# Loads of x in eight pieces, stores of h issued by POOL, routing behind later tiles, and result rows loaded by SP

## Chip, cores and metric

The kernel runs on one core of one Trainium2 chip. The metric is device time in microseconds of one execution. Engines: PE (TensorE), DVE (VectorE), ACT (ScalarE), POOL (GpSimd) and SP (SyncE), which here only issues transfers.

## The reference

```python
def cond(x, conditions, weights):                      # x: 32 x 64 x 512, weights: 200 x 64 x 64
    return einsum('bct,bcd->bdt', x, weights[conditions])
def ffn(x, rms_weight, router_w, w_gate, w_up, w_down, sw_gate, sw_up, sw_down):
    h = rmsnorm(x, rms_weight).reshape(2048, 512)
    probs = softmax(h @ router_w)                      # 8 experts
    topv, topi = top_k(probs, 2); topv = topv / sum(topv)
    g, u = h @ w_gate[e], h @ w_up[e]                  # 512 -> 256, for each expert e
    moe = sum over the 2 chosen e: topv * ((silu(g) * u) @ w_down[e])
    shared = (silu(h @ sw_gate) * (h @ sw_up)) @ sw_down
    return moe + shared
out = x + ffn(cond(x, itok, cond_weights), ...)
```

## The kernel before

The 2048 rows are 16 tiles of 128, handled in 8 pairs in front. For each pair POOL gathers the condition weights (L481), DVE puts them on the diagonals of `bd` (L630), PE multiplies x with them in f32 (`condition`, L1059), ACT squares and sums (`square`, L914), POOL makes the norm factor (`norm_factors`, L490 and L492), and ACT and DVE write the normalised row as two f16 halves, high (`normalise`, L920) and low (`h_low`, L635). Six PSUM banks take turns. SP transposes each finished tile (`turn_h`, L382) into `hT`, PE multiplies it with the router (`route`, L1068), and SP stores all pairs of h to DRAM (`store_h`, L387), since routed rows are gathered from there. Meanwhile the shared expert's weights are measured (`weight_sums` L931, `down_max` L643, `fold` L1163, `spread` L1168), scaled, and split in high and low halves on ACT (L937, L943) and DVE (L685, L694).

Then come N = 55 tile steps t. Steps 0 to 7 take tiles 0 to 7 through the shared expert, steps 8 to 46 take 39 tiles of routed rows through their experts, steps 47 to 54 take tiles 8 to 15 through the shared expert. At step t PE runs `gate_up(t)` (12 matmuls, L1091), `down(t-2)` (6, L1119) and `transpose_a(t-1)` (L1103); ACT the silu, the scaling of a, its high half (L967) and `take_y(t-2)` (L978); DVE `gated(t)` (L821 to L833) and the low half (`a_low`, L838). Every engine runs its own list in the order in which the loops write it, and waits on semaphores.

Routing sits between these steps: on DVE `choose` (L730 to L744, the two best experts of a row), `order_experts` (L749 to L757), `place_slots`, `mark_steps`, `mark_rows` (L793, one-hot rows), `slot_tables`, `step_tables`; on PE `ranks` and `invert` (L1141); on POOL `mark_tokens` (L546); on ACT the exp of the margin (L1019), which needs another activation table. With the order known SP loads expert 1, 2, 3 (`load_expert`, L375 to L377), later ones three steps after another has left its stage buffer. The functions `sums_at`, `fold_at`, `high_at` and `down_low_at` give the step at which each part of an expert's preparation is issued.

For a routed step POOL gathers its 128 rows of h (`gather`, L531, four steps ahead), SP transposes them (`turn_rows`, L401), and POOL scatters the result y to `y_rows` (L538). For tiles 0 to 7 POOL adds x to y (`add_x`, L524) and SP stores the sum (`store_base`, L406); `load_sums` (L417) brings it back with x near the end. In the tail both result rows of a token are loaded (`load_y`, L1006, issued by ACT); on even tiles ACT scales the second row (L1012), POOL adds the pair (`pair_up`, L552) and DVE does one operation (L861), on odd tiles DVE does two (L859, L861); SP stores the output (L449).

Of the kernel before, what the change touches and what calls it, by code (L numbers as in the profile page):

```python
# [28 lines left out]
def adaln_moe_kernel(nc, x, cond, cond_w, rms_w, router_w, w_gate, w_up, w_down, s_gate, s_up, s_down, out):  # L29
# [31 lines left out]
    with ExitStack() as ctx:  # L61
# [139 lines left out]
        x_loaded = [sem(f"x_loaded{g}") for g in range(3)]  # L201
# [72 lines left out]

        def need(n):

            return R0 + LEAST * (n - 1)

        def sums_at(n, m):

            return (3, 5)[n - 1] + m * (n - 1) if n < 3 else need(n) - 9 + m

        def fold_at(n):

            return (4, 7)[n - 1] if n < 3 else need(n) - 6

        def high_at(n, c):

            return (5 if n == 1 else need(n) - 4) + (c + 1) // 2
# [5 lines left out]
        def on_pool(i):  # L295

            return i % 2 == 0
# [54 lines left out]
        def _(sp):  # L352
# [4 lines left out]
            def load_x(g, lo, hi):  # L357
                sp.dma_start(x_all[:, lo:hi, :], x_tiles[:, lo:hi, :]).then_inc(x_loaded[g], 16)

            def load_shared():  # L360
                sp.dma_start(stage[:, 0, 0:DC * F], s_gate.rearrange("(p c) f -> p (c f)", c=DC)).then_inc(stage_loaded[0], 16)
                sp.dma_start(stage[:, 0, DC * F:GU], s_up.rearrange("(p c) f -> p (c f)", c=DC)).then_inc(stage_loaded[0], 16)
                sp.dma_start(stage[:, 0, GU:WE], s_down.rearrange("(p c) d -> p (c d)", c=FC)).then_inc(stage_loaded[0], 16)
# [19 lines left out]

            def store_h(b):

                source = h_early[:, 2 * b:2 * b + 2, :] if 2 * b < HE else h[:, 2 * b - HE:2 * b - HE + 2, :]
                sp.dma_start(h_rows[b * 2 * P:(b + 1) * 2 * P, :].rearrange("(i p) t -> p i t", p=P), source  # L387
                             ).then_inc(early_stored if 2 * b < HE else h_stored, 16)
# [42 lines left out]
            for t in range(N):  # L431
                if t == 1:
# [3 lines left out]
                    load_expert(3)  # L436
                if R0 <= t + 3 < N:
                    turn_rows(t + 3)
# [6 lines left out]
                if 0 <= t - 3 < R0:  # L445
                    store_base(t - 3)
            for i in range(NT):
# [45 lines left out]

# [733 lines left out]
```

## Time and profile before

| | us |
|---|---|
| median of 3 runs | 359.33 (356.13 to 360.33) |
| profiled execution | 357.28 |
| its span | 355.5 |
| busy: PE, DVE, ACT, POOL | 275.3, 221.4, 174.4, 133.8 |
| PE clock, mean share of full speed | 0.916 |

The span is the part of the execution that the trace covers. Engines work side by side, so their busy times overlap. A chain of waits follows the last instruction back to whatever released each one.

### The profile page before, as it was taken

The numbers are of one execution on the slowest core, as the hardware profiler recorded it, in microseconds if no ns is written. First come the engines' busy times: TensorE is split into PE (matmuls) and PEld (weight loads), VectorE is DVE, ScalarE is ACT, GpSimd is POOL, SyncE is SP. The second block draws the span as 40 slices with busy tenths as digits, with TensorE's granted clock in tenths as the row PEclk, the third lists the DMA queues.
The fourth block names the chain that finished last, engine by engine and source line by source line (L and its number), as shares of the span: only waits on it lengthen the run. The fifth ranks groups of instructions, "written<-read, shape, count | busy, mean of one in ns | idle before, by whom it ended". The sixth has DMA issues, their size and how long they took to land.

```text
span 355.5 us, 5544 instructions
## 1 busy us (share of the span) xinstructions
PE 275.3 (77%) x1418; PEld 135.7 (38%) x1418; DVE 221.4 (62%) x658; ACT 174.4 (49%) x354; POOL 133.8 (38%) x145
## 2 busy tenths in 40 slices
PE   1738739595776886989898999999999889999300
PEld 0214334243332342545453454545554445455100
DVE  3335676976471775767776778776533333456897
ACT  1347671154453554767766677656443444334500
POOL 4585410212343442435352445445554312102630
PEclk9978956988988998999999899999999999999965
DMA  6696989880652278998989799977698994499745
GB/s 215 227 311 129 151 151 376 302 360 32 148 148 69 62 207 214 206 246 198 317 168 292 129 287 227 179 176 185 184 208 255 240 294 109 89 352 386 300 167 216
DMA packets 91821, 75.65 MB, mean 213 GB/s; under 512 B 70666, under 2 KB 70666, under 8 KB 91792
## 3 DMA queue, kind: packets, MB, share of 16 engines
q1 hardware_dynamic: 80688, 49.59, 55.0%
q0 software_dynamic: 6752, 17.31, 17.4%
q10 hardware_dynamic: 4352, 8.39, 6.5%
q8 instruction: 14, 0.23, 0.3%
q14 instruction: 15, 0.12, 0.1%
HBM read 41.72 MB, written 20.71 MB: 176 GB/s over the span
## 4 chain that ended last, share of the span: by engine, by line
PE 35%; DMA 23%; issue 14%; DVE 12%; POOL 6%; ACT 5%; SPq 4%; ACTq 0%; DVEq 0%; POOLq 0%
PE pG L1091 19%; PE pY L1119 10%; DMA stage<-in_L_ffn_w_down_dram 8%; DMA ring<-ring 6%; DMA cw<-in_L_cond_weights_dram,cond_idx 4%; DMA ring<-h_rows,from_rows 3%; PE pC L1059 2%; DVE stage L859 2%; SPq L401 2%; DVE stage L861 2%; POOL y L524 2%; POOL ring L531 2%; PE pT L1103 2%; POOL cw L481 1%; SPq L371 1%
## 5 line engine op out<-in xcount | busy, mean ns | idle before, releaser
L1091 PE MATMUL pG<-W,ring 128*128 (+1 forms) x564 | 131.6, 384 | 5.9 <-DMA ring<-ring 2.9
L1119 PE MATMUL pY<-W,aT 128*128 (+1 forms) x330 | 86.1, 400 | 21.7 <-DVE aT L838 20.9
L1091 PEld LDWEIGHTS pG<-W,ring 128*128 128x128 f16 x564 | 56.2, 100 | 64.0 <-issue 9.6
L538 POOL DMA_INDIRECT y_rows<-y,to_rows x39 | 39.5, 1013 | 95.8 <-ACT y L978 94.0
L1119 PEld LDWEIGHTS pY<-W,aT 128*128 128x128 f16 x330 | 32.1, 101 | 63.0 <-issue 18.8
L838 DVE TENSOR_TENSOR aT<-pT,aT 128x256 f16<-128x256 f32 x55 | 23.3, 424 | 51.5 <-ACT aT L967 51.2
L978 ACT ACTIVATE y<-pY,y_scale 128x512 f32<-128x512 f32 x47 | 32.1, 684 | 41.1 <-PE pY L1119 40.0
L531 POOL DMA_INDIRECT ring<-h_rows,from_rows x39 | 44.1, 1130 | 17.1 <-issue 10.6
L821 DVE SCALAR_TENSOR_TENSOR a<-pG,h,silu 128x256 f32<-128x256 f32 x39 | 18.8, 482 | 28.7 <-ACT silu L953 28.6
L960 ACT ACTIVATE a_scaled<-a,r 128x256 f32<-128x256 f32 x55 | 27.6, 501 | 18.5 <-DVE r L828 17.9
L953 ACT ACTIVATE silu<-pG,h 128x256 f32<-128x256 f32 x39 | 18.3, 470 | 34.0 <-PE pG L1091 34.0
L937 ACT ACTIVATE W<-stage,row_scl 128x512 f16<-128x512 f32 x36 | 25.6, 716 | 6.4 <-DVE row_scl L670 6.4
L685 DVE SCALAR_TENSOR_TENSOR W<-stage,row_scl,W 128x512 f16<-128x512 f32 x36 | 26.2, 752 | 2.4 <-ACT W L937 2.4
L1103 PEld LDWEIGHTS pT<-ident,a_scaled 128*128 128x128 f32 x110 | 21.9, 199 | 8.9 <-issue 1.9
L1091 PE MATMUL pG<-W 128*128 128x512 f16 x96 | 24.8, 412 | 0.0
L931 ACT ACTIVATE W<-stage 128x1024 f16<-128x1024 f32 x18 | 19.0, 1053 | 11.4 <-DMA stage<-in_L_ffn_w_down_dram 11.4
L824 DVE TENSOR_REDUCE amax<-a 128x1 f32<-128x256 f32 x55 | 23.1, 420 | 1.9
L1103 PE MATMUL pT<-ident,a_scaled 128*128 128x128 f32 x110 | 22.4, 287 | 0.0
L524 POOL TENSOR_TENSOR y<-y,W 128x512 f32<-128x512 f32 x8 | 10.1, 1262 | 29.6 <-ACT y L978 29.5
L967 ACT ACTIVATE aT<-pT 128x256 f16<-128x256 f32 x55 | 20.2, 368 | 1.6 <-PE pT L1103 1.6
L552 POOL TENSOR_TENSOR W<-W 128x512 f32<-128x512 f32 x8 | 11.8, 1491 | 23.1 <-ACT W L1012 23.1
L953 ACT ACTIVATE silu<-pG,unscale 128x256 f32<-128x256 f32 x16 | 7.6, 472 | 21.8 <-PE pG L1091 21.8
(175 smaller groups left out, 289.2 us busy)
## 6 DMA issues: line engine op xcount, KB each, us to landing
W<-y_rows ACTq DMA_DIRECT2D x16, 512.0 KB, 6.5
stage<-in_L_ffn_w_gate_dram SPq DMA_DIRECT2D x8, 512.0 KB, 4.1
stage<-in_L_ffn_w_up_dram SPq DMA_DIRECT2D x8, 512.0 KB, 5.3
stage<-in_L_ffn_w_down_dram SPq DMA_DIRECT2D x8, 512.0 KB, 7.2
out_dram<-stage SPq DMA_DIRECT2D x16, 256.0 KB, 2.0
h_rows<-W SPq DMA_DIRECT2D x5, 512.0 KB, 6.0
W<-in_x_dram SPq DMA_DIRECT2D x2, 1024.0 KB, 6.6
W<-in_x_dram SPq DMA_DIRECT2D x1, 2048.0 KB, 11.5
```

The lines of the kernel that those rows point to most:

```text
L531: g_.indirect_dma_start(out=rows[:, s, :], out_offset=None, in_=h_rows, in_offset=IndirectOffsetOnAxis(ap=from_rows[:, t - R0:t - R0 + 1], ...
L538: g_.indirect_dma_start(out=y_rows, out_offset=IndirectOffsetOnAxis(ap=to_rows[:, t - R0:t - R0 + 1], axis=0), in_=y[:, t % RING, :], in_o ...
L685: ins = v.scalar_tensor_tensor(gu_chunk(W[:, n, 1, 0:GU], c), gu_chunk(stage[:, n % ST, 0:GU], c), row_scl[:, n % 2, c:c + 1], gu_chunk(W[ ...
L824: v.tensor_reduce(amax[:, k:k + 1], a[:, k, :], AX.X, ALU.max, apply_absolute_value=True).then_inc(row_scales, 1)
L838: v.tensor_tensor(aT[:, t % 2, 1, :], a_bank(t), aT[:, t % 2, 0, :], ALU.subtract).then_inc(alo_ready, 1)
L937: sc.activation(gu_chunk(W[:, n, 0, 0:GU], c), gu_chunk(stage[:, n % ST, 0:GU], c), ACT.Copy, scale=row_scl[:, n % 2, c:c + 1]).then_inc(g ...
L953: sc.activation(silu[:, k, :], pG[k][:, 0:F], ACT.Silu, scale=gate_scale(t)).then_inc(silu_ready, 1)
L960: sc.activation(a_scaled[:, t % 2, :], a[:, t % 2, :], ACT.Copy, scale=r[:, t:t + 1]).then_inc(as_ready, 1)
L978: sc.activation(y[:, s, :], pY[t % 2][:, :], ACT.Copy, scale=y_scale[:, t:t + 1]).then_inc(y_ready, 1)
L1091: ins = t_.matmul(pG[t % 2][:, :].rearrange("p (m f) -> p m f", m=2), rows_of(t)[:, u * DC + c, :], gu_chunk(W[:, e, w, 0:GU], c), start=( ...
L1103: ins = t_.transpose(a_bank(t)[:, c * P:(c + 1) * P], chunks[:, c, :], ident[:, :])
L1119: ins = t_.matmul(pY[t % 2][:, :], aT[:, t % 2, u, c * P:(c + 1) * P], W[:, e, w, GU + c * D:GU + (c + 1) * D], start=(c == 0 and m == 0), ...
```

## The change

SP loads x in eight pieces of two tiles with a semaphore each, the three shared weight matrices between them with a semaphore each, and waits between the issues for pieces that it has issued earlier. The stores of h move from SP, where they stood behind the last transpose of h, to POOL, one behind the norm factors of each pair from the third on. PE lays the router products of tiles 12 to 15 behind `gate_up(0)` and behind step 1, and `ranks` behind step 2; on DVE `choose` moves to step 1, ordering to step 2, the one-hot rows to steps 3 and 4. The shared weights are prepared one to three pairs earlier, and the measuring, folding and first scaling of expert 1 stand one step later. POOL's `add_x(t)` stands at step t+2 instead of t+3. The result rows are loaded by SP, 4 at step 50, 4 at step 51 and 8 behind the loop. Twelve tiles (0 to 11) are paired on POOL instead of the eight even ones, ACT scales three tiles a step from step 51, and DVE combines two tiles a step from step 52.

```diff
-            load_x(0, 0, 4)
-            load_x(1, 4, 8)
-            sp.wait_ge(cw_loaded[1], 32)
-            load_shared()
-            load_x(2, 8, NT)
+            load_x(0)
+            load_x(1)
+            load_shared(0)
+            sp.wait_ge(x_loaded[0], 16)
+            load_shared(1)
+            sp.wait_ge(x_loaded[1], 16)
+            load_x(2)
+            sp.wait_ge(shared_loaded[0], 16)
+            load_x(3)
+            sp.wait_ge(shared_loaded[1], 16)
+            load_shared(2)
+            for b in range(4, NP):
+                sp.wait_ge(x_loaded[b - 2], 16)
+                load_x(b)
             for i in range(NT):
                 turn_h(i)
-            for b in range(HE // 2, NP):
-                store_h(b)
-            for b in range(HE // 2):
-                store_h(b)
...
+                if R1 + 3 <= t < R1 + 5:
+                    for i in range(4 * (t - R1 - 3), 4 * (t - R1 - 2)):
+                        load_y(i)
                 if R0 <= t + 3 < N:
                     turn_rows(t + 3)
...
# POOL
             for b in range(NP):
                 norm_factors(b)
                 if b + 3 < NP:
                     gather_cond(b + 3)
                 if b >= 4:
                     constants(b - 4)
+                if b >= 2:
+                    store_h(b - 2)
+            store_h(NP - 2)
+            store_h(NP - 1)
...
-            mark_tokens()
-            for t in range(R1 + 3):
-                if 0 <= t - 3 < R0:
-                    add_x(t - 3)
+            for t in range(2, R1 + 3):
+                if t == 3:
+                    mark_tokens()
+                if 0 <= t - 2 < R0:
+                    add_x(t - 2)
# DVE
-            choose()
             for t in range(N + 2):
                 if t < N:
                     gated(t)
-                if t == 0:
-                    order_experts()
-                    place_slots()
-                    mark_steps()
...
                 if 1 <= t <= N:
                     a_low(t - 1)
                 if t == 1:
+                    choose()
+                if t == 2:
+                    order_experts()
+                    place_slots()
+                    mark_steps()
...
-                if t >= R1 + 6:
-                    combine(t - R1 - 6)
+                if t >= R1 + 5:
+                    combine(2 * (t - R1 - 5))
+                    combine(2 * (t - R1 - 5) + 1)
# ACT
+                if t >= R1 + 4:
+                    for i in range(3 * (t - R1 - 4), min(3 * (t - R1 - 3), 12)):
+                        scale_second(i)
# PE
+                if t < 2:
+                    route_pair(6 + t)
+                if t == 2:
+                    ranks()
```

DVE where the front ends and the tile steps begin; `h<-pY` is the last pair's low half, L685 and L694 (L722 and L731 after) the shared expert's low halves, L730 ff. (L768 ff.) `choose`, L821 (L859) the gating of a tile. Before:

```order
L685 SCALAR_TENSOR_TENSOR W<-stage,row_scl,W 128x2x256 x2
L694 SCALAR_TENSOR_TENSOR W<-stage,scl,W 128x1024
L730 TENSOR_SCALAR logits<-pL,router_unscale 128x128
L731 TENSOR_REDUCE red<-logits 128x16
L732 TENSOR_TENSOR cw<-logits,red 128x128
L733 SCALAR_TENSOR_TENSOR cw<-cw,prefer 128x128
L734 TENSOR_REDUCE red<-cw 128x16
L735 TENSOR_TENSOR chosen<-prefer,red 128x128
L736 SCALAR_TENSOR_TENSOR cw<-chosen,cw 128x128
L737 TENSOR_REDUCE margin<-cw 128x16
L740 TENSOR_TENSOR cw<-cw,margin 128x128
L741 SCALAR_TENSOR_TENSOR cw<-cw,prefer 128x128
```

After:

```order
L859 SCALAR_TENSOR_TENSOR a<-pG,unscale,silu 128x256
L862 TENSOR_REDUCE amax<-a 128x1
L864 TENSOR_SCALAR q<-amax 128x1
L866 RECIPROCAL r<-q 128x1
L868 TENSOR_TENSOR y_scale<-q,unscale 128x1
L859 SCALAR_TENSOR_TENSOR a<-pG,unscale,silu 128x256
L862 TENSOR_REDUCE amax<-a 128x1
L864 TENSOR_SCALAR q<-amax 128x1
L866 RECIPROCAL r<-q 128x1
L868 TENSOR_TENSOR y_scale<-q,unscale 128x1
L876 TENSOR_TENSOR aT<-pT,aT 128x256
L768 TENSOR_SCALAR logits<-pL,router_unscale 128x128
```

The gating of tiles 0 and 1 and the low half of tile 0 now stand ahead of `choose`.

POOL from the last norm factors to the first gathers of routed rows; `h_rows<-h` is a store of h, `y<-y,W` the add of x, `ring<-ring,token` is `mark_tokens`, `ring<-h_rows` a gather for one step. Before:

```order
L490 TENSOR_SCALAR var<-ss 128x2
L492 TENSOR_TENSOR rstd<-var,mhalf 128x2
L507 IOTA iota_step 128x39
L508 IOTA iota_row 128x128
L546 TENSOR_TENSOR ring<-ring,token 128x1248
L524 TENSOR_TENSOR y<-y,W 128x512 x2
L531 DMA ring<-h_rows,from_rows 128x1024
L524 TENSOR_TENSOR y<-y,W 128x512
L531 DMA ring<-h_rows,from_rows 128x1024
L524 TENSOR_TENSOR y<-y,W 128x512
```

After:

```order
L511 TENSOR_SCALAR var<-ss 128x2
L513 TENSOR_TENSOR rstd<-var,mhalf 128x2
L535 IOTA iota_step 128x39
L536 IOTA iota_row 128x128
L519 DMA h_rows<-h 128x2x1024 x3
L557 TENSOR_TENSOR y<-y,W 128x512
L579 TENSOR_TENSOR ring<-ring,token 128x1248
L557 TENSOR_TENSOR y<-y,W 128x512 x2
L564 DMA ring<-h_rows,from_rows 128x1024
L557 TENSOR_TENSOR y<-y,W 128x512
L564 DMA ring<-h_rows,from_rows 128x1024
L557 TENSOR_TENSOR y<-y,W 128x512
```

Three stores stand behind the last norm factors. The gather for step 8 had the adds of tiles 0 and 1 ahead of it and now has those of 0, 1 and 2; each later gather up to that of step 13 likewise has one more.

SP at the end: `stage<-in_x` is the last load of sums, `ring<-h_rows` the transposes for steps 47 to 54, `W<-y_rows` the loads of result rows. Before:

```order
L417 DMA stage<-in_x_dram 128x4x512
L401 DMA_TRANSPOSE ring<-ring 128x8x128 x2
L417 DMA stage<-in_x_dram 128x4x512
L401 DMA_TRANSPOSE ring<-h_rows 128x8x128 x8
L449 DMA out_dram<-stage 128x512 x16
L61 UNCONDITIONAL_BRANCH
```

After:

```order
L420 DMA stage<-in_x_dram 128x4x512
L404 DMA_TRANSPOSE ring<-h_rows 128x8x128 x6
L428 DMA W<-y_rows 128x2x512 x4
L404 DMA_TRANSPOSE ring<-h_rows 128x8x128
L428 DMA W<-y_rows 128x2x512 x4
L404 DMA_TRANSPOSE ring<-h_rows 128x8x128
L428 DMA W<-y_rows 128x2x512 x8
L470 DMA out_dram<-stage 128x512 x16
```

Four loads stand ahead of the transpose for step 53 and eight ahead of that for step 54; they were on ACT's queue.

## Rows read from the trace of the kernel before

**Rows 1.** The page, part 4: the chain that ended last, by engine.

```profile
PE 35%; DMA 23%; issue 14%; DVE 12%; POOL 6%; ACT 5%; SPq 4%; ACTq 0%; DVEq 0%; POOLq 0%
```

**Rows 2.** Timeline (start us, us, engine, line, operation): gate_up on PE.

```profile
54.50 5.28 PE L1091 MATMUL pG<-W 128*128 128x512 f16 x12
...
110.76 4.45 PE L1091 MATMUL pG<-W,ring 128*128 x12 [2.83 <-issue]
...
320.28 2.75 PE L1091 MATMUL pG<-W,ring 128*128 128x512 f16 x12
...
324.39 2.75 PE L1091 MATMUL pG<-W,ring 128*128 128x512 f16 x12
```

**Rows 3.** Chain of waits in order of time: start us, us, what.

```profile
120.31 1.26 POOL y L524
121.72 4.22 DMA ring<-h_rows,from_rows
...
129.46 6.47 DMA stage<-in_L_ffn_w_down_dram
```

**Rows 4.** Timeline, end of the front: router tiles (L1068) and shared weights.

```profile
46.78 0.48 PE L1068 MATMUL pL<-router,W 128*128 128x8 f16 x12 [0.26 <-DMA W<-h]
...
50.06 1.41 DVE L685 SCALAR_TENSOR_TENSOR W<-stage,row_scl,W 128x512 f16<-128x512 f32 x2
...
52.30 2.08 SPq L387 DMA_DIRECT2D h_rows<-h  x3
...
54.16 0.48 PE L1068 MATMUL pL<-router,W 128*128 128x8 f16 x12 [0.77 <-DMA W<-h]
```

**Rows 5.** One line's instructions: gathers of condition weights (ns min/median/max).

```profile
L481 POOL DMA_INDIRECT cw<-in_L_cond_weights_dram,cond_idx x16: 944/962/1167, 5.5 to 36.1; - x16
...
DMA to landing us min/median/max: 2.4/4.5/6.5
```

**Rows 6.** Waits of 0 to 62 us: total us, times, longest.

```profile
POOL var L490 <- ACT ring L914: 11.9, 4, 4.5
```

**Rows 7.** Windows: busy of PE, PEld, DVE, ACT, POOL; PEclk, DMA share, GB/s.

```profile
30.00:40.00 10.00, 7.38 (x73) 3.54 (x72) 6.45 (x11) 9.61 (x24) 7.75 (x16) 1.00 0.79 128
40.00:50.00 10.00, 5.31 (x72) 3.15 (x68) 7.69 (x23) 6.66 (x14) 2.30 (x8) 0.65 0.72 137
50.00:60.00 10.00, 7.29 (x65) 3.73 (x66) 6.49 (x17) 1.45 (x3) 0.00 (x0) 0.50 1.03 313
...
320.00:330.00 10.00, 8.67 (x43) 4.38 (x42) 6.30 (x20) 4.76 (x11) 2.55 (x2) 1.00 1.06 387
```

**Rows 8.** Timeline, routing: first and last of choose, a tile's work, the inversion.

```profile
54.68 0.35 DVE L730 TENSOR_SCALAR logits<-pL,router_unscale 128x128 f32<-128x128 f32 x1 [2.02 <-PE pL L1068]
...
58.74 0.29 DVE L744 TENSOR_TENSOR sel<-chosen 128x128 f16<-128x128 f32 x1
...
63.51 0.17 DVE L757 CAST order_i<-order_f 128x8 int32<-128x8 f32 x1
...
67.53 0.48 DVE L821 SCALAR_TENSOR_TENSOR a<-pG,unscale,silu 128x256 f32<-128x256 f32 x1
...
69.91 0.41 DVE L838 TENSOR_TENSOR aT<-pT,aT 128x256 f16<-128x256 f32 x1
...
84.44 1.27 PE L1141 MATMUL pL<-ring,h 128*128 128x39 f16 x32
```

**Rows 9.** Groups of lines, 54 to 111 us: busy us, mean ns, idle before.

```profile
L793 DVE TENSOR_TENSOR h<-iota_row,row_f 128x1024 f16<-128x1024 f16 x4 | 4.7, 1224 | 0.0
...
L643 DVE TENSOR_REDUCE mx<-stage 128x1 f32<-128x1024 f32 x2 | 2.4, 1212 | 0.0
...
L1019 ACT ACT_TABLE_LOAD x1 | 1.3, 1283 | 0.0
```

**Rows 10.** Timeline, POOL: the add of tile 7.

```profile
123.69 1.26 POOL L524 TENSOR_TENSOR y<-y,W 128x512 f32<-128x512 f32 x1
```

**Rows 11.** Timeline, tail: pairing on POOL, combining on DVE.

```profile
327.69 0.48 DVE L821 SCALAR_TENSOR_TENSOR a<-pG,unscale,silu 128x256 f32<-128x256 f32 x1 [0.20 <-ACT silu L953]
...
333.14 7.95 POOL L552 TENSOR_TENSOR W<-W 128x512 f32<-128x512 f32 x5 [1.36 <-ACT W L1012]
...
336.68 3.30 DVE L861 SCALAR_TENSOR_TENSOR stage<-W,share,stage 128x512 f32<-128x512 f32 x2
...
352.24 0.75 DVE L861 SCALAR_TENSOR_TENSOR stage<-W,share,stage 128x512 f32<-128x512 f32 x1
```

**Rows 12.** Chain of waits: the transpose behind the load of sums.

```profile
257.65 10.73 DMA ring<-ring
```

More of the change, by code:

```diff
@@ L200, in adaln_moe_kernel @@
         small_loaded = sem("small_loaded")
-        x_loaded = [sem(f"x_loaded{g}") for g in range(3)]
+        x_loaded = [sem(f"x_loaded{b}") for b in range(NP)]
+        shared_loaded = [sem(f"shared_loaded{m}") for m in range(3)]
         cleared = sem("cleared")
@@ L446, in _ @@
                     store_base(t - 3)
+            for i in range(8, NT):
+                load_y(i)
             for i in range(NT):
@@ L508, in constants @@
                     g_.iota(iota_row[:, :], [[1, P]], base=0, channel_multiplier=0, **small).then_inc(const_ready, 1)
-            for b in range(3):
-                gather_cond(b)
+            gather_cond(0)
+            gather_cond(1)
+            gather_cond(2)
             pool.wait_ge(cleared, 4)
@@ L855, in combine @@
                 if on_pool(i):
-                    dve.wait_ge(paired, i // 2 + 1)
+                    dve.wait_ge(paired, i + 1)
                 else:
@@ L900, in _ @@
                     take_post(t - 2)
-                if t >= R1 + 6:
-                    combine(t - R1 - 6)
-            for i in range(N + 2 - R1 - 6, NT):
+                if t >= R1 + 5:
+                    combine(2 * (t - R1 - 5))
+                    combine(2 * (t - R1 - 5) + 1)
+            for i in range(2 * (N + 2 - R1 - 5), NT):
                 combine(i)
@@ L1016, in _ @@
                     silu_gate(t)
-                if t == 3:
-                    act.wait_ge(margin_ready, 1)
-                    sc.activation(p2[:, :], margin[:, :], ACT.Exp).then_inc(p2_ready, 1)
                 for n in range(1, NE):
@@ L1022, in _ @@
                         weight_sums(n, 0)
[L1023 removed]
+                    if n > 1 and t == high_at(n, 0):
                         gate_up_high(n, 0)
[L1025 removed]
+                    if n > 1 and t == high_at(n, 1):
                         gate_up_high(n, 1)
@@ L1032, in _ @@
                     a_high(t - 1)
+                if t == 1:
+                    act.wait_ge(margin_ready, 1)
+                    sc.activation(p2[:, :], margin[:, :], ACT.Exp).then_inc(p2_ready, 1)
                 for n in range(1, NE):
@@ L1035, in _ @@
                         weight_sums(n, 1)
+                    if n == 1 and t == high_at(n, 0):
+                        gate_up_high(n, 0)
+                    if n == 1 and t == high_at(n, 1):
+                        gate_up_high(n, 1)
                     if t == high_at(n, 2):
@@ L1171, in _, with route_pair @@
             spread_small()
-            for b in range(NP + 3):
-                if b < NP:
-                    for i in (2 * b, 2 * b + 1):
-                        condition(i)
+            def route_pair(b):
+                for i in (2 * b, 2 * b + 1):
+                    route(i)
+            for b in range(NP):
+                for i in (2 * b, 2 * b + 1):
+                    condition(i)
                 if b >= 3:
-                    for i in (2 * b - 6, 2 * b - 5):
-                        route(i)
+                    route_pair(b - 3)
+                if b == 4:
+                    fold(0)
                 if b == 5:
-                    fold(0)
-                if b == 6:
                     spread(0)
+            route_pair(5)
             e = [0] * (N + 1)
```

114 lines of the change are left out of this document (61 added, 53 removed).

## Prediction

> **What bounds the kernel now.** I read the page first: the chain that ended last is only 35% TensorE (PE), 23% DMA, 14% issue and 12% VectorE (DVE) [rows 1]. So the middle of the kernel is PE's, and the ends are not. The starts of gate_up on PE give three stretches [rows 2]. Tile step 0 starts at 54.50 us. Steps 0 to 7 then take 56.3 us, seven a step, because DVE does the routing and the first expert's weights between the tiles; late steps take 4.1 (320.28 to 324.39). After the last gate_up (324.39) come 30 us of tail. In front, the gathers of condition weights, the transposes of h on SP's queue and gate_up(0), 5.28 us where a later one takes 2.75, follow each other. At the start of the routed steps the chain goes POOL's add of x, gather, transpose, load of an expert [rows 3]. In the tail it is DVE alone.
>
> The change touches each of the three. I walk them in order, against the profiled execution (357.28 us, span 355.5; the median of the runs shown is 359.33, so this execution is 2 us on the fast side).
>
> **Front: start of step 0, 54.50 to about 48.** Before, PE does all sixteen router tiles first; the last ends at 54.64, tiles 10 and 11 at 47.26 [rows 4]. After, tiles 12 to 15 go behind gate_up(0) and gate_up(1), so 47.3 is what the same times leave. The other wait, the shared expert's low half, ended at 51.5 [rows 4]; its scale now comes two pairs earlier and its last chunks stand ahead of the last pair's h on DVE, so it no longer decides. Its cover is the router tiles; without them it would be about 46. Loading x in pieces, each waiting for one two back, keeps fewer bytes ahead of gathers: their landing was 4.5 in the median against 6.5 at worst [rows 5], so 2 us less. Against that stand the stores. SP issued all eight from 52.30 on, behind the last transpose of h [rows 4]; now POOL issues them, six up to its last norm factors. No direct DMA by POOL is in this trace. The nearest rows are its gathers of 128 rows, 0.96 us each [rows 5]; a store has 256 rows, so 1.0 to 1.9 us, or 6 to 12 for those six, and less than 1 is possible since no indices are read. POOL's waits for ScalarE (ACT) in front are 11.9 us [rows 6], which hide most of it. At 1.5 each the rest is inside the delay below. The 4 MB also moves under transposes and gathers. DMA was busy 0.79 and 0.72 in 30 to 50 us, and 1.03 in 50 to 60, when the stores ran at 313 GB/s [rows 7]: 4 MB at that rate is some 13 us of the queues, of which 5 fit in that idle share, and some in 20 to 30, where x is now gone earlier. I take 2.7 us of delay (bounds 0 and 7). So 47.3 - 2 + 2.7 = 48, bounds 45 and 54. The Trainium skill (Trainium Kernel Development and Optimization, Key Constraints) says that DMAs issued from SP, ACT and POOL share the same 16 engines, and that issuing from several saves only sequencer time. By that rule the move itself gains nothing after 54 and its bytes cost in front; this is the mechanism of rival 3.
>
> **Steps 0 to 7: 56.3 before, 57.5 after.** Choosing experts ran under gate_up(0) (54.68 to 59.03, 4.35 us) and was free [rows 8]. Now it stands on DVE behind tile 1: gate_up(0) 5.3, two router tiles 1.0, gate_up(1) 2.75 [rows 2, 4], then gating and the round trip of a tile through ACT, 2.8 from L821 to L838 [rows 8], and 0.6 of silu: it starts 12.4 after step 0, at 60.4. From there to the end of the inversion of the slot table: choose with exp and two ACT table loads (1.28 each) behind the margin 5.8, tile 2's own work 2.4, order 2.1, slots and marks 4.0, tile 3 2.4, one-hot rows 2.4 (L793), tile 4 2.6, rows 2.4 and the maximum 1.2 (L643), fold and inversion 1.8 [rows 8, 9]: 27.1. Before, from 54.68 to 85.71 it was 31.0, with one tile's step more between. From the inversion to step 8: 25.0 before, with steps 5, 6 and 7 started in between; now only 6 and 7 are, and the weight scale of expert 1 moves to step 6: I count 18.0 (2.1 slot tables, 4.8 to the end of gate_up(6), 2.2 gating, 2.2 scale, 2.7 low half and maximum, 4.0 around tile 7). Sum 48 + 12.4 + 27.1 + 18.0 = 105.5 for step 8, against 110.76: **5.3 us earlier**, bounds 1 later and 9 earlier. The order of experts is known at about 70, before at 63.7 [rows 8], and the first experts land at about 78, by the 6.47 of a load [rows 3]; ACT meets them at step 4, so that is hidden, up to 1 us.
>
> **Steps 8 to 12: 2.8 us lost.** A detail of the order matters. POOL's add of tile k now stands one step earlier than before, so the gather for step 13 stands behind the add of tile 7 and not of tile 6. That add was at 120.31 and is on the chain: add, gather 4.22, transpose on SP, then the load of expert 4, 6.47, for which ACT waits [rows 3]. The next add started at 123.69, 3.4 later [rows 10]. Another wait may hide part of it: bounds 0 and 4, I take 2.8. From step 13 to 50 nothing is changed.
>
> **Tail: 3 us gained.** Before, DVE does eight tiles with two operations and eight with one, 24 of 0.75 us, up to 352.99 [rows 11], one tile a step while PE runs; now twelve tiles are paired on POOL and two tiles a step are combined, 20 operations, starting at step 52 (322.7). Four operations less are 3 us, and up to ten more lie beside PE's last steps. But where POOL's pairing runs, DVE's pair of operations took 3.30 instead of 1.5, and POOL's five 7.95, 1.59 each against 1.27 [rows 11]. Twelve pairings of 1.4 to 1.6 take 318 to 339, and meanwhile a DVE step is 2.9 of tile work and 3.0 of combining, 5.9 against PE's 4.1: the gating for step 54 slips from 327.7 to about 332.4. After it: 2.2 to the end of tile work, tiles 4 and 5 at 1.5 each, then 0.7 each for six, 1.4 each for four, two more post tiles and the wait for down(54): 350. Against 352.99 that is 3, bounds 6.5 gained and 2 lost.
>
> **Sum.** 5.3 - 2.8 + 3.0 = 5.5 us: 351.8 for an execution like the profiled one. The runs shown average 358.3, 1 us above it, so I say **353**.
>
> **Rivals.**
> 1. *More comes through.* Gathers and transposes don't feel the stores (step 0 at 46), the load of expert 4 is met by ACT anyway, and the pairing collides less: 7.3 + 0 + 6 = 13, so 345. For: DMA moved only 128 to 137 GB/s in 30 to 50 [rows 7]. Against: its busy share there. Chance 0.18.
> 2. *The tail gives it back.* Rows are loaded by SP between its last transposes: four loads (2 MB) ahead of the one for step 53, eight ahead of 54. A transpose behind one load of 1 MB took 10.73 us [rows 12]; at 387 GB/s [rows 7] 1 MB more is 2.7. The one for 53 would be issued at about 311 (an estimate: three steps of 4.1 before gate_up(54), and the last load's issue), land 13.4 later at 324, and gate_up(53) wants it at 320.3; that for 54 at 333. PE then ends 6 to 8 later, DVE does not have enough to fill it, and the tail is 2 longer: 5.3 - 2.8 - 2 = 0.5, so 358. The page DMA: Bandwidth & Descriptors of the Trainium skill (Queues, rings and completion order) has descriptors of one queue consumed in ring order on an engine, with round robin only between queues; by that rule moving the loads from ACT's queue to SP's turns sharing into standing behind. Against: with slack on PE from slow DVE steps, a landing by 325 costs nothing. Chance 0.22.
> 3. *Slower: the stores stretch the front.* Each store between pairs lengthens the transposes of h and the gathers, and POOL's norm factors wait behind it. The last router tile then decides, since choosing waits for all 16. It decides from a start of choosing later than 66 (60.4 in my walk); at 68 step 8 is at 113, 2.3 later than before, expert 4's load 2.8 later and the tail unchanged by collisions: +5.1, so 363. For: 1.03 busy whenever the stores run. Against: transposes had 4 us each of latency but not of work. Chance 0.17.
> 4. *The change doesn't do what it says.* SP reaches the transposes of h only after the last piece of x; if pieces come slowly (5 us each, two in flight) SP is there at 20 instead of 19, so it is no matter, and stores wait for nothing on POOL. Chance 0.03, at 357.
>
> My own case has 0.40. The range **345 to 362** leaves out some 0.1 below and 0.1 above. A measurement tells about 1% (3.6 us) from no change. Faster than 355.7: my case and rival 1, with a little of rival 2: 0.60. Within 1%: 0.23. Slower than 362.9: 0.17.
>
> **What would show it.** In the profile of the changed kernel: gate_up(0) at 46 to 50, right behind two router tiles; the POOL stores at 1 to 2.1 us each; the last router tile and sel at about 65; order_i near 70; step 8 at 105 to 106; a wait of ACT for expert 4 longer by about 3; combining at two tiles a step from step 52, at 1.5 us under pairing; no wait of PE for the transpose of steps 53 and 54 above 1 us. It is wrong if step 0 starts after 52, if gate_up(53) or gate_up(54) waits for its transpose by 3 or more, or if steps 0 to 7 take over 60 us.

## The result

The changed kernel takes 365.85 us in the median of 4 executions (362.28 to 367.68), the kernel before beside it 358.41 (356.13 to 360.33): a ratio of 1.024, 95% interval 1.017 to 1.031. It is slower, where 353 was forecast. The profiled execution took 364.25 us (span 362.5) against 357.28 (355.5), 7.0 more.

Where the 7 us lie is read from the starts of gate_up on PE, stage by stage, as in [rows 2]:

| stage, profiled executions | before | after | difference | forecast |
|---|---|---|---|---|
| start of step 0 | 54.5 | 50.6 | -3.9 | -6.5 |
| step 0 to start of choosing the experts | 0.2 | 16.6 | +16.5 | +12.2 |
| choosing to end of the inversion | 31.0 | 26.5 | -4.6 | -3.9 |
| inversion to step 8 | 25.0 | 21.4 | -3.6 | -7.0 |
| start of step 8 | 110.8 | 115.1 | **+4.4** | -5.3 |
| steps 8 to 13 | 31.1 | 37.5 | **+6.4** | +2.8 |
| steps 13 to 54 | 182.5 | 181.9 | -0.6 | 0 |
| step 54 to DVE's last operation | 28.6 | 25.6 | -3.1 | -3.0 |

The differences are taken before rounding.

Timeline of PE in the changed kernel (start us, us, engine, line, operation, and in brackets the wait with what ended it), from the last router tile ahead of step 0 to the last of all:

```profile
50.26 0.48 PE L1105 MATMUL pL<-router,W 128*128 128x8 f16 x12 [0.41 <-DMA W<-h]
50.59 4.59 PE L1130 MATMUL pG<-W 128*128 128x512 f16 x12
55.63 0.46 PE L1105 MATMUL pL<-router,W 128*128 128x8 f16 x12 [0.45 <-DMA W<-h]
58.56 0.48 PE L1105 MATMUL pL<-router,W 128*128 128x8 f16 x12 [2.47 <-DMA W<-h]
58.90 5.28 PE L1130 MATMUL pG<-W 128*128 128x512 f16 x12
...
64.39 0.80 PE L1105 MATMUL pL<-router,W 128*128 128x8 f16 x24
```

Tiles 12 and 13 of the router, laid behind gate_up(0), still wait for their transposes of h (W<-h), and gate_up(1) stands behind them. DVE's choosing follows:

```profile
67.23 0.34 DVE L768 TENSOR_SCALAR logits<-pL,router_unscale 128x128 f32<-128x128 f32 x1
...
76.36 0.17 DVE L795 CAST order_i<-order_f 128x8 int32<-128x8 f32 x1
```

The chain of waits of this stretch has the transposes in it twice:

```profile
35.15 6.34 DMA W<-W
...
49.57 8.94 DMA W<-h
```

The last six transposes of h, as SP's queue sees them, and the landing of all sixteen; first the kernel before, then the changed one:

```profile
L382 SPq DMA_TRANSPOSE W<-h x6: 1232/1336/1338, 42.2 to 50.9; - x6
...
DMA to landing us min/median/max: 3.1/3.3/6.8
```

```profile
L391 SPq DMA_TRANSPOSE W<-h x6: 1316/2684/3442, 42.6 to 56.3; - x6
...
DMA to landing us min/median/max: 3.3/5.4/8.9
```

The same windows of both (columns as in [rows 7]), before and after:

```profile
40.00:45.00 5.00, 3.97 (x40) 2.07 (x37) 3.78 (x17) 1.66 (x5) 1.07 (x4) 0.79 0.78 154
45.00:50.00 5.00, 1.34 (x39) 1.08 (x35) 3.91 (x6) 5.00 (x10) 1.23 (x4) 0.50 0.67 121
50.00:55.00 5.00, 2.29 (x50) 1.76 (x51) 2.98 (x5) 1.26 (x2) 0.00 (x0) 0.50 1.03 251
```

```profile
40.00:45.00 5.00, 3.94 (x28) 1.99 (x29) 3.20 (x6) 4.21 (x11) 2.64 (x7) 0.50 1.13 317
45.00:50.00 5.00, 1.90 (x37) 1.21 (x35) 3.03 (x5) 4.04 (x7) 2.69 (x6) 0.50 1.19 273
50.00:55.00 5.00, 4.74 (x24) 1.85 (x24) 2.21 (x3) 0.00 (x0) 0.72 (x1) 0.57 1.13 253
```

With the stores beside them the DMA engines are full from 40 us on (1.13 to 1.19, before 0.78 and 0.67 up to 50), at twice the bytes up to 50 us, and a transpose holds SP's queue for 2.7 us in the median instead of 1.3. The first of the six goes out at 42.6 instead of 42.2, the last at 56.3 instead of 50.9. POOL itself pays little: a store is 0.79 us.

Between step 8 and step 13 it is the chain of [rows 3], later and longer. Timeline of POOL, then the chain of waits, of the changed kernel:

```profile
126.39 1.82 POOL L564 DMA_INDIRECT ring<-h_rows,from_rows  x1 [0.15 <-issue]
128.35 1.26 POOL L557 TENSOR_TENSOR y<-y,W 128x512 f32<-128x512 f32 x1
129.77 1.02 POOL L564 DMA_INDIRECT ring<-h_rows,from_rows  x1 [0.16 <-issue]
```

```profile
136.06 1.29 SPq L404
...
139.63 7.01 DMA stage<-in_L_ffn_w_down_dram
```

129.77 is the gather for step 13, 14.65 us after the start of step 8; in the kernel before it was issued at 121.72 [rows 3], 10.96 after it. The transpose of its rows goes out 6.3 us after it, at 136.06 (4.3 before: 126.02), and expert 4's last load takes 7.01 (6.47). The three differences, 3.7, 2.0 and 0.5, make 6.2 of the 6.4.

### The profile page after: what moved, and what is told of

Its sections match the earlier page's. It is cut to its first block, busy times and chain, and to the rows that moved or that the text cites. A ratio compares the mean times of both kernels' runs of the same rounds, so it can differ in the third digit from the quotient of the medians.

```text
span 362.5 us, 5557 instructions
## 1 busy us (share of the span) xinstructions
PE 279.6 (77%) x1418; PEld 136.7 (38%) x1418; DVE 223.0 (62%) x654; ACT 177.4 (49%) x358; POOL 144.4 (40%) x157
## 4 chain that ended last, share of the span: by engine, by line
PE 32%; DMA 25%; DVE 21%; issue 10%; ACT 6%; SPq 3%; POOL 2%; ACTq 0%; DVEq 0%; POOLq 0%
PE pG L1130 17%; PE pY L1160 9%; DMA ring<-ring 6%; DMA stage<-in_L_ffn_w_down_dram 6%; DMA ring<-h_rows,from_rows 5%; DVE stage L899 4%; DMA cw<-in_L_cond_weights_dram,cond_idx 3%; DMA W<-h 2%; PE pC L1096 2%; DVE a L859 2%; DVE amax L862 2%; DMA W<-W 2%; PE pY L1096 2%; PE pT L1142 1%; ACT aT L1010 1%
## 5 line engine op out<-in xcount | busy, mean ns | idle before, releaser
L1160 PE MATMUL pY<-W,aT 128*128 (+1 forms) x330 | 85.1, 396 | 26.7 <-DVE aT L876 26.1
L1160 PEld LDWEIGHTS pY<-W,aT 128*128 128x128 f16 x330 | 31.9, 100 | 67.8 <-issue 23.6
L1021 ACT ACTIVATE y<-pY,y_scale 128x512 f32<-128x512 f32 x47 | 32.1, 684 | 37.2 <-PE pY L1160 37.2
L564 POOL DMA_INDIRECT ring<-h_rows,from_rows x39 | 42.7, 1096 | 19.1 <-issue 10.9
L859 DVE SCALAR_TENSOR_TENSOR a<-pG,h,silu 128x256 f32<-128x256 f32 x39 | 18.8, 481 | 30.2 <-ACT silu L996 30.1
L557 POOL TENSOR_TENSOR y<-y,W 128x512 f32<-128x512 f32 x8 | 10.5, 1309 | 42.9 <-ACT y L1021 42.7
L1130 PE MATMUL pG<-W 128*128 128x512 f16 x96 | 27.3, 444 | 0.0
L722 DVE SCALAR_TENSOR_TENSOR W<-stage,row_scl,W 128x512 f16<-128x512 f32 x36 | 26.0, 748 | 1.8 <-ACT W L980 1.8
L862 DVE TENSOR_REDUCE amax<-a 128x1 f32<-128x256 f32 x55 | 23.1, 420 | 1.9
L585 POOL TENSOR_TENSOR W<-W 128x512 f32<-128x512 f32 x12 | 17.6, 1492 | 15.8 <-ACT W L1048 15.8
L859 DVE SCALAR_TENSOR_TENSOR a<-pG,unscale,silu 128x256 f32<-128x256 f32 x16 | 7.7, 481 | 19.0 <-ACT silu L996 18.9
```

Of the source, the lines that this page charges most:

```text
L564: g_.indirect_dma_start(out=rows[:, s, :], out_offset=None, in_=h_rows, in_offset=IndirectOffsetOnAxis(ap=from_rows[:, t - R0:t - R0 + 1], ...
L722: ins = v.scalar_tensor_tensor(gu_chunk(W[:, n, 1, 0:GU], c), gu_chunk(stage[:, n % ST, 0:GU], c), row_scl[:, n % 2, c:c + 1], gu_chunk(W[ ...
L859: v.scalar_tensor_tensor(a[:, k, :], pG[k][:, F:2 * F], gate_scale(t), silu[:, k, :], ALU.mult, ALU.mult).then_inc(a_ready, 1)
L862: v.tensor_reduce(amax[:, k:k + 1], a[:, k, :], AX.X, ALU.max, apply_absolute_value=True).then_inc(row_scales, 1)
L1021: sc.activation(y[:, s, :], pY[t % 2][:, :], ACT.Copy, scale=y_scale[:, t:t + 1]).then_inc(y_ready, 1)
L1130: ins = t_.matmul(pG[t % 2][:, :].rearrange("p (m f) -> p m f", m=2), rows_of(t)[:, u * DC + c, :], gu_chunk(W[:, e, w, 0:GU], c), start=( ...
```

## Experiments

One theory at first: the loss is made of two parts, the stores beside the transposes and the early add of x ahead of the gather for step 13, while the rest of the change gains. The rivals: the routing between the tiles is at fault, or the tail is. Kernel 1 is that of experiment 1, and so on. All ratios are to the kernel before, run beside it on the same chip. Twelve executions of one kernel spread over up to 11 us, so where no ratio is given, the runs did not give an interval, and the starts of the steps carry the verdict.

**1. Stores of h back on SP's queue, behind its last transpose.**

```
-                if b >= 2: store_h(b - 2)          (POOL; and the last two)
+            for b in range(HE // 2, NP): store_h(b)   (SP, behind turn_h)
+            for b in range(HE // 2): store_h(b)
```

> The changed kernel with the stores of h back on SP, behind its last transpose. If the stores stretch the transposes of h (landing 7.0 us in the median for the last six in the changed kernel, 3.3 before), they land in 3.5 to 4.5 again, choosing starts at 62 to 63 instead of 67.2, step 8 at 110 to 112 instead of 115.1, and the kernel is 3 to 5 us faster than the changed one, about 361. If the place of the routing is at fault whatever the stores do, choosing still starts after 66 and the time stays within 1 us of 365.

Measured: median 356.76 (350.76 to 360.63; before 356.93). The profiled execution took 356.92. Choosing starts at 60.65 and step 8 at 108.8, 6.3 earlier than in the changed kernel; steps 8 to 13 still take 36.0 us. Choosing and step 8 come earlier than I expected, and the median is 9 us under the changed kernel's, where I expected 3 to 5. So the stores are the larger part, and undoing them leaves the other standing.

**2. The add of tile t one step later on POOL, as before.** The edit is add_x(t - 3) for add_x(t - 2).

> The changed kernel with POOL's add of x at step t+3 as before. If the gather for step 13 behind the add of tile 7 makes the load of expert 4 late, that gather comes 3.5 us earlier after step 8, steps 8 to 13 take 33 to 34 us instead of 37.5, and the kernel is 3 to 4 us faster, about 362. If that load is late for another reason (the order of experts known later, transposes behind it), nothing changes.

Measured: median 362.74 (355.27 to 366.16). Step 8 is at 115.9, unchanged. The gather for step 13 goes out 11.6 us behind it instead of 14.65, and steps 8 to 13 take 32.1 us instead of 37.5. The add's place is worth 5.4 us there. The profiled execution is the fastest of the four (355.27), and 4.4 of the 9 us that it lies under the changed kernel's are in steps 13 to 54, which the edit doesn't touch; the median of four, 3 us under the changed kernel's, points the same way but doesn't prove the size.

**3. The routing back ahead of step 0.** Router tiles 12 to 15, choosing, ordering and the schedule of expert 1 where they stood before. The stores stay on POOL, and the add stays early.

> The changed kernel with the routing and the schedule of expert 1 placed as before: all 16 router tiles ahead of gate_up(0), choose ahead of step 0. If the stores alone delay the last router tile (ended 59.0, and 54.6 before), choosing starts at 58 to 60, step 8 comes 56 later at 115 to 116, and the time is within 1.5 us of the changed kernel. If the place of the routing is at fault, step 8 is at 111 or earlier and the kernel is 4 us faster.

Measured: median 368.56 (360.54 to 370.96), ratio 1.041 (1.028 to 1.053). In the profiled execution, the fastest of the four, step 0 goes from 50.6 to 60.6 and step 8 from 115.1 to 117.3. The place of the routing is not what makes step 8 late: with the stores where they are, it saves 2.1 us up to there. But steps 8 to 13 take 33.5 us here and 37.5 in the changed kernel, so step 13 starts at 150.8 here and at 152.6 there. Whether the placing saves anything in the whole is not shown by these two: their medians are 2.7 apart, and their ranges overlap.

**4. The new tail alone, on the kernel before.**

> The kernel before with the tail part alone: result rows loaded by SP, twelve tiles paired on POOL, two combined a step. If the tail gave its 3 us in the changed kernel, this is 2.5 to 4 us faster than before, about 355, with 25.5 us from the start of gate_up(54) to DVE's end instead of 28.6. If loads ahead of transposes on SP's queue cost as much, it is 0 to 2 us slower and gate_up(53) or gate_up(54) waits for its transpose.

Measured: median 356.83, ratio 1.001 (0.995 to 1.007). In the trace the tail from the start of gate_up(54) (323.8) to DVE's end (350.3) is 26.5 us against 28.6. So 2.1 us are there in the profiled execution, and too little to be seen in the whole; the 2.5 to 4 us that I expected there are not.

The same trace shows how much a stage differs by itself: steps 8 to 13 take 28.2 us here and 31.1 in the kernel before, though nothing in them was edited.

**5. Only the stores on POOL, on the kernel before.**

> The kernel before with one part of the change: the eight stores of h issued by POOL between the pairs' norm factors. In this kernel all routing stands ahead of step 0, so if the stores' transfers stretch the transposes that are in flight beside them, the last router products come at 60 to 64 us (before: 54.2), step 0 starts at 60 to 64 (before: 54.5) and the profiled time is 362 to 367 us, ratio 1.015 to 1.03. Rival (the stores cost only in the changed order, where shared steps' weights and products compete with the routing): the last router products stay below 56 and the ratio is 1.00.

Measured: median 370.44 (361.19 to 375.73; before 359.17). The one profiled is the slowest of the four, so only its front is used here. Timeline of PE, last router tile and step 0:

```profile
60.59 0.48 PE L1069 MATMUL pL<-router,W 128*128 128x8 f16 x12 [0.59 <-DMA W<-h]
60.94 5.28 PE L1092 MATMUL pG<-W 128*128 128x512 f16 x12
```

Against 54.16 [rows 4] and 54.50 [rows 2] that is 6.4 us, and step 8 is later by 6.5 (117.3). One line moved from one queue to another costs the whole front 6.4 us, whatever else is in the change. The fastest execution here lies 7.6 us above the fastest of the kernel before beside it (353.55); what the slower ones lose beyond that is left open.

**6. Only the early add, on the kernel before.**

> The kernel before with one part of the change: the add of tile t on POOL one step earlier, so that the gather for step 13 stands behind the add of tile 7. If that place is what costs 3.5 to 6 us between step 8 and step 13 of the changed kernel, this kernel shows it alone: POOL waits ahead of the gather for step 13, which is issued 14 us or more after the start of step 8 (before: 11.0), steps 8 to 13 take 34 to 37 us (before: 31.1), ratio 1.005 to 1.015. Rival (the gather is late only because the routing ends late): it is issued 11 us after step 8 and the ratio is 1.00.

Measured: median 362.57, ratio 1.021 (1.016 to 1.026). Timeline of POOL (adds of tiles 6 and 7, gathers for steps 12 and 13):

```profile
118.96 1.26 POOL L524 TENSOR_TENSOR y<-y,W 128x512 f32<-128x512 f32 x1 [8.48 <-ACT y L978]
120.37 1.82 POOL L531 DMA_INDIRECT ring<-h_rows,from_rows  x1
122.34 1.26 POOL L524 TENSOR_TENSOR y<-y,W 128x512 f32<-128x512 f32 x1 [0.15 <-ACT y L978]
123.75 1.01 POOL L531 DMA_INDIRECT ring<-h_rows,from_rows  x1 [0.15 <-issue]
```

The gather for step 13 goes out 14.0 us behind step 8 (109.8), steps 8 to 13 take 34.6 instead of 31.1: 3.5 us, as the theory has it. The ratio says some 7. The profiled execution is 8.6 above the one of the kernel before. Beside the 3.5, most of that is in steps 24 (9.8 us, before 7.7) and 40 (6.4, before 5.1), where the other kernels differ among themselves by 3 us and more too (4.9 to 7.7, and 4.1 to 8.1), and in the tail, 31.1 us instead of 28.6. I don't put these down to the add, but no run here shows what they come from.

Step 12, in which ACT waits for expert 4, tells the two places of the add apart in all fourteen kernels: it takes 12.6 to 14.8 us in the five with the early add and 7.5 to 10.3 in the nine with the later one. Between kernels that differ in nothing else, steps 8 to 13 are 3.5 us apart (this one), 5.4 (kernel 2), 4.1 (kernels 1 and 8) and 3.9 (kernels 7 and 9).

**7. Stores on POOL, but only once all sixteen transposes of h have landed.** It tells the time of the transfers from the engine that issues them.

```
+            for i in range(NT):
+                pool.wait_ge(h_turned[i], 16)
+            for b in range(NP):
+                store_h(b)
```

> The changed kernel with the eight stores of h still issued by POOL, but only once all sixteen transposes of h have landed, so that no transfer of theirs lies beside a transpose. If it is the transfers' time that stretches the transposes, the last router product comes at 57 to 59 us as with the stores in SP's row (the changed kernel: 65.2), the choosing starts at 60 to 62 and step 8 at 107 to 110. If it is POOL's queue or POOL's row (its instructions late for DVE and ACT), the last router products stay at 63 to 65 and step 8 at 113 to 116. Steps 8 to 13 stay long (36 to 38 us) by either. Time by the first: ratio 0.995 to 1.005; by the second 1.02.

Measured: median 355.54 (352.10 to 360.31; before 359.17), profiled 353.56. The last six transposes of h with the landing of all sixteen, and the start of PE's steps:

```profile
L391 SPq DMA_TRANSPOSE W<-h x6: 1231/1330/1339, 42.7 to 50.4; - x6
...
DMA to landing us min/median/max: 3.1/3.3/5.3
```

```profile
48.41 4.37 PE L1130 MATMUL pG<-W 128*128 128x512 f16 x12 [0.77 <-DVE W L722]
52.61 0.75 PE L1105 MATMUL pL<-router,W 128*128 128x8 f16 x24
53.22 2.75 PE L1130 MATMUL pG<-W 128*128 128x512 f16 x12
...
56.03 0.75 PE L1105 MATMUL pL<-router,W 128*128 128x8 f16 x24
```

Transposes are back at 1.33 us on the queue, router tiles 12 to 15 wait for nothing, gate_up(1) is 2.75 instead of 5.28, choosing starts at 59.03 and step 8 at 105.7. It is when the transfers run that counts, not who issues them. This edit also takes the stores out from between POOL's norm factors, but those were not held up by them: in the changed kernel POOL had waited 3.16 us for ACT before the norm factors of the last pair (46.46), here 2.42 (45.09), and the first of the last six transposes goes out at 42.6 there and 42.7 here. The lateness arises behind it: the last goes out at 56.3 and 50.4. Steps 8 to 13 stay long, 35.8. The Trainium skill (Trainium Kernel Development and Optimization, Key Constraints) has DMAs of SP, ACT and POOL on the same 16 engines; by that rule the gated stores do as well from POOL as from SP, and the traces agree: step 8 is at 105.7 here and at 108.8 from SP, and with the add late at 108.5 and 108.7 (kernels 9 and 8).

**8. Both parts mended: stores on SP, add late.**

> The changed kernel with two of its parts undone: the stores of h back behind the last transposes in SP's row, and the add of tile t on POOL back to one step later, so that the gather for step 13 is no longer issued behind it. My theory now: the loss is made of these two parts, +4.4 us up to step 8 (stores beside the transposes) and +6.4 us from step 8 to step 13 (late gather); the rest of the change (x in eight pieces, routing between the steps, the tail) gains. With both undone step 8 should start at about 108.8, steps 8 to 13 should take 31 to 32 us, 13 to 54 some 178 to 182 us, and the tail 25.5 us, so the profiled time is 350 to 354 us and the ratio to the kernel before 0.98 to 0.99. Rival A (the parts hide each other; what one gives, the next wait takes): a ratio of 1.00, with steps 8 to 13 or 13 to 54 longer by the gain of step 8. Rival B (the two losses are not the cause): ratio above 1.01.

Measured: median 355.10, ratio 0.996 (0.991 to 1.001). Step 8 at 108.7, steps 8 to 13 31.9, 13 to 54 182.4, tail 26.5: profiled 353.81. Up to step 13 the stages come as expected, 13 to 54 is at the upper end, the tail is 1 us longer than I said, and the profiled time is in my range. The ratio is above what I said, and its interval holds 1: rival A's 1.00 fits the whole, but not its mechanism, since neither steps 8 to 13 nor 13 to 54 took back the 2 us gained at step 8 (31.9 and 182.4, before 31.1 and 182.5). In the medians less is left than in the profiled pair.

**9. Both mended: gated stores on POOL, add late.**

> The changed kernel with its two losing parts mended: the stores of h issued by POOL once all sixteen transposes of h have landed, and the add of tile t one step later on POOL. From the two kernels that had one of them each: step 8 at 105 to 107 us, steps 8 to 13 in 32 us, steps 13 to 54 in 178 to 182 us, a tail of 25.5 us: profiled 348 to 352 us, ratio 0.975 to 0.99. Rival (the gain of one part is eaten by the next wait): 353 to 355 and a ratio of 0.99 to 1.0.

Measured: median 354.55, ratio 0.991 (0.987 to 0.996); profiled 350.50. Step 8 is at 108.5, where I said 105 to 107 from the 105.7 of kernel 7, and most of that is lost by step 6 (88.8 against 86.5). Timeline of step 5 here (DVE, PE), then in kernel 7:

```profile
76.48 2.28 DVE L831 TENSOR_TENSOR h<-iota_row,row_f 128x1024 f16<-128x1024 f16 x1
...
85.89 2.73 PE L1160 MATMUL pY<-W,aT 128*128 128x512 f16 x6
```

```profile
76.85 1.21 DVE L831 TENSOR_TENSOR h<-iota_row,row_f 128x1024 f16<-128x1024 f16 x1
...
85.00 1.46 PE L1160 MATMUL pY<-W,aT 128*128 128x512 f16 x6
```

The one-hot rows of DVE meet POOL's adds (74.22 to 77.68 here) and take 1.1 longer; PE then waits 4.15 us for the maxima instead of 3.07, and its next six products run at half the clock, 1.3 longer. Together that is 2.4, the difference at step 6. Of my two cases the profiled execution fits the first, and the ratio the rival (0.99 to 1.0).

**10. As 9, with the tail of the kernel before.**

> The kernel with both parts mended, and the tail of the kernel before (rows of y loaded by ACT, pairs combined one behind the other, every second pairing on POOL). If the new tail is worth the 3 us that the trace of the changed kernel shows from the start of the last step to DVE's end, this kernel takes 2 to 3 us longer than its neighbour and its tail is 28 to 29 us. Rival (the new tail gives nothing back in the whole time, since what it does earlier slows the last steps): the two have the same time within 1 us.

Measured: median 355.39, ratio 0.993 (0.989 to 0.998). Its tail is 28.6 us against 26.5 with the new one, 2.1 again in the trace; in the medians the two are 0.8 apart, inside their intervals. The new tail is a gain that the traces show twice and that is too small for the whole time to show.

**11. As 9, with the routing back ahead of step 0.**

> The kernel with both parts mended, and the routing where it stood before: all tiles' routing products, the choosing and the order of the experts ahead of step 0 or beside it. With the transposes clear of the stores the last routing product comes at 54 to 56 us, step 0 at 55 to 57, the choosing at 55 to 57 (placed later: 59), step 8 at 109 to 111 (placed later: 106) and the time 3 to 5 us above its neighbour: that is the placing's own worth. Rival (placing is worth nothing, since the rows for step 8 are what is waited for): step 8 at 105 to 107 with either.

Measured: median 355.57, ratio 0.993 (0.988 to 0.998). Step 0 at 52.6 instead of 47.8, step 8 at 109.1 instead of 108.5. Five us won in front by the placing are 0.6 at step 8, and nothing at step 13: 139.6 here, 140.4 in kernel 9. The 3 to 5 us that I gave it are wrong, and the rival (worth nothing) fits, though it put step 8 at 105 to 107.

What is left of the change in this kernel's front, x in eight pieces and the shared weights prepared earlier, was not tested alone. Against the kernel before, step 0 is 1.9 us earlier here and step 8 1.7.

**12. As 9, with PE's transpose of expert 2's maxima behind down(5).** Step 8 came late in all of these. In the changed kernel PE waits in step 7 for DVE's maxima of expert 2, with down(5) behind that wait:

```profile
107.23 0.37 PE L1204 MATMUL pC<-ident,mx 128*3 128x128 f32 x1 [4.04 <-DVE mx L680]
108.25 2.72 PE L1160 MATMUL pY<-W,aT 128*128 128x512 f16 x6 [0.65 <-issue]
110.77 0.63 PE L1142 MATMUL pT<-ident,a_scaled 128*128 128x128 f32 x2
115.12 4.76 PE L1130 MATMUL pG<-W,ring 128*128 x12 [3.72 <-issue]
```

and DVE ends the last three low quarters of expert 1's weights just ahead of step 8 (112.74 + 2.18 = 114.92):

```profile
112.40 0.42 DVE L876 TENSOR_TENSOR aT<-pT,aT 128x256 f16<-128x256 f32 x1 [3.40 <-ACT aT L1010]
112.74 2.18 DVE L722 SCALAR_TENSOR_TENSOR W<-stage,row_scl,W 128x512 f16<-128x512 f32 x3
```

```
 for t in range(N + 2):                    # PE
-    if t == fold_at(n): fold(n)
+    if t == fold_at(n) and n != 2: fold(n)
     ...
     down(t - 2, e[t - 2])
+    if t == fold_at(2): fold(2)
```

> The kernel with both parts mended, and one more step moved: PE transposes expert 2's maxima (fold(2), step 7) behind down(5) instead of ahead of it. It is to tell what the 21.4 us between the inversion's products and step 8 are made of. My theory: step 8 does not wait for its rows (their transpose was issued at 99.12 in the changed kernel) but for the last three low quarters of expert 1's weights on DVE, which stand behind step 6's a, which stands behind down(5) on PE, which waits 4.0 us for DVE's maxima of expert 2. Then PE's wait for the maxima ahead of down(5) goes, step 8 starts at 105 to 106.5 (its neighbour gated_add_late: 108.5), and the profiled time is 347.5 to 350.5, ratio 0.98 to 0.99. Rival A (step 8 waits for its rows, or for something else later than 108): step 8 stays at 108 to 109. Rival B (step 8 comes earlier, but the next gather or expert load takes it back): step 8 at 105 to 106.5 and step 13 at 140 as its neighbour.

Measured: median 351.96 (350.05 to 353.16; before 359.22), ratio 0.985 (0.978 to 0.991). Timeline of PE, then of DVE:

```profile
99.36 1.64 PE L1160 MATMUL pY<-W,aT 128*128 128x512 f16 x6 [2.12 <-DVE aT L876]
101.28 0.37 PE L1204 MATMUL pC<-ident,mx 128*3 128x128 f32 x1 [0.29 <-issue]
101.45 0.63 PE L1142 MATMUL pT<-ident,a_scaled 128*128 128x128 f32 x2
106.26 4.97 PE L1130 MATMUL pG<-W,ring 128*128 x12 [4.18 <-issue]
```

```profile
103.85 2.20 DVE L722 SCALAR_TENSOR_TENSOR W<-stage,row_scl,W 128x512 f16<-128x512 f32 x3
```

Step 7 to step 8 is 11.8 us instead of kernel 9's 15.0, step 8 at 106.3 instead of 108.5, step 13 at 138.4 (kernel 9: 140.4). Step 8 starts 0.2 us after DVE's low quarters end in the changed kernel (114.92), in kernel 9 (108.28) and here (106.05). So step 8 waited for its weights, which hung on a wait of PE that had nothing to do with them. This kernel is faster than the one before by more than kernel 9 is. Its profiled execution (352.14) is not faster than kernel 9's (350.50) and above my 347.5 to 350.5: steps 13 to 54 took 183.0 us in the one and 179.4 in the other. The ratios, 0.985 and 0.991, speak for a gain of some 0.6% over kernel 9, but their intervals overlap, so it is not shown in the whole time.

## Why the prediction was wrong

The forecast was 5.5 us gained and the profiled pair lost 7.0. The 12.5 us between are 2.6 at step 0, 4.2 up to choosing, -0.6 to the inversion, 3.4 to step 8, 3.6 to step 13, and -0.6 from there on. Of the three signs of being wrong that I gave, one came: steps 0 to 7 take 64.5 us, over 60.

- **Start of step 0 at 48: missed by 2.6, and not by the term of the stores.** The stores cost about what I took, 2.7: the router product of tile 11 ends at 50.7 in the changed kernel and at 47.6 and 47.2 in kernels 7 and 9, and step 0 starts at 50.6, 48.4 and 47.8. What failed is the rest of the sum, 47.3 - 2. In kernels 7 and 9 tile 11 is as late as in the kernel before (47.3), so the 2 us for x in pieces are not there; the gathers landed after 4.7 us in the median in the changed kernel, and 4.5 before [rows 5]. And gate_up(0) waits 0.77 and 0.56 us in them for DVE's low half of the shared weights (L722), which I had said no longer decides.
- **A store at 1.5 us on POOL: 0.79.** Too high, and without weight, as its cover (POOL's waits for ACT) was there.
- **Step 0 to choosing, 12.4 us: this is the step that failed first.** It was 16.6. I took the transposes of the last four tiles as landed once gate_up(0) is over, and charged the stores' delay to the twelve tiles ahead of step 0 alone. But the delay grows with each transpose in the queue: in the changed kernel the last is issued 5.4 us later. Tile 13 waits 2.47 us, gate_up(1) stands behind it, and having waited PE runs it at 1.2 GHz: 5.28 us where I had 2.75. The granted clock is 0.54 in 60 to 65 us; in kernel 7, where gate_up(1) took 2.75, it is 1.00 in 53.2 to 56.
- **Choosing to the inversion, 27.1: 26.5.** Right.
- **Inversion to step 8, 18.0: 21.4.** I counted "4.0 around tile 7". The walk had DVE's and ACT's work one behind the other and not PE's wait of 4.04 us for the maxima of expert 2, down(5) behind it at 2.72 us (1.2 GHz) instead of 1.47, and three low quarters behind tile 6's a instead of one (2.18 us instead of 0.75). Kernel 12 takes that wait from ahead of down(5): step 7 is 3.2 us shorter and step 8 comes 2.2 earlier than in kernel 9.
- **Steps 8 to 13, 2.8 lost: 6.4.** The mechanism was right, the size not. The place of the add was worth 3.5 to 5.4 in four pairs of kernels (I had 2.8, bounds 0 to 4). In the changed kernel the gather for step 13 is 3.7 later behind step 8, its transpose goes out 6.3 us after it instead of 4.3, and the load is half a us longer. Why that gather was slow is not settled: its rows landed 5.8 us after its issue, 5.3 in kernel 1, but 3.6 with the early add on the kernel before. The placing of the routing may have a part in it: with the early add, steps 8 to 13 take 33.5 and 34.6 us where the routing stands ahead of step 0 (kernels 3 and 6), and 35.8 to 37.5 where it stands later.
- **Tail, 3.0 gained: 3.05.** Right for the profiled pair (DVE's pair of operations beside POOL's pairing took 3.15 us, as I took from 3.30 in [rows 11]). Kernels 4 and 10 put it at 2.1.
- **Rival 2 fell.** PE waits for no transpose at steps 53 and 54: the starts are 4.1 us apart in the changed kernel (326.3, 330.4, 334.5). The most that any of these kernels shows is 1.09 us, in kernel 1 at step 54.
- **Rival 3 was the case**, with 0.17. It decides "from a start of choosing later than 66": choosing starts at 67.23. It said 363 for the median, which was 365.85, and put step 8 at 113 (115.1). What spoke against it in my text, that "transposes had 4 us each of latency but not of work", is not so: each held SP's queue for 1.3 us, and for 2.7 when the engines were full. My own count had the size: 0.79 and 0.72 busy in 30 to 50 us [rows 7] left 5 us of room for 13 us of stores. Of the eight left over I charged 2.7, and moved alone (kernel 5) the stores cost 6.4 at the last router tile.

## What to carry to other kernels

A bulk transfer that nobody waits for is not free to move earlier: look at which small transfers on the path (here transposes) are in flight in the same stretch, and what the DMA share has left. Hold it back until they have landed; who issues it is second. When work is laid between other work, ask of each piece what is queued behind it on its engine, PE in particular: here a single transpose of maxima that waits cost 2 to 3 us and one add ahead of a gather 3.5 to 5.4, and the whole rearrangement with stores and add mended gains about 3 (kernel 9).

## What the runs showed of the hardware

- With DMA engines at 1.13 to 1.19 busy, each of the last six transposes of h held SP's queue 2.7 us in the median instead of 1.3, and the sixteen landed after 5.4 in the median instead of 3.3. The loss is in the queue as well as in the transfer.
- A store of 512 KB issued by POOL holds POOL for 0.79 us (L519), less than a gather of 128 rows (0.96 [rows 5]).
- A small DVE operation that meets an add on POOL can be held until that add ends. Timeline of kernel 9 (DVE, POOL), then of kernel 7 for the same DVE line:

```profile
91.41 1.73 DVE L817 TENSOR_SCALAR position<-position 128x39 f32<-128x39 f32 x1
...
91.81 1.27 POOL L557 TENSOR_TENSOR y<-y,W 128x512 f32<-128x512 f32 x1
```

```profile
90.45 0.36 DVE L817 TENSOR_SCALAR position<-position 128x39 f32<-128x39 f32 x1
```

  Not every one is: beside the next add (94.30 to 95.57) DVE's L862, L864 and L866 take their usual 0.42, 0.15 and 0.16 us, and only L868 behind them takes 0.56 instead of 0.14 and ends with the add.

- Single executions of a kernel differ by several us without any edit, and the traces show where. Steps 13 to 54, which no edit touches before step 50, take 177.5 to 186.1 us in all kernels but the fifth (192.9). The difference lies in single steps between 13 and 29 and between 40 and 44; apart from step 53 in kernel 1, the others take the same to 0.1 us in each. What starts it is left open.
